# Row transposes of the FFN inputs moved from TensorE to transposing DMA

**Profile.** One profiled execution on the slowest core, in us unless ns is written; L12 is line 12 of the kernel. 1 busy time (PEld: TensorE's weight loads), 2 busy tenths in 40 slices (PEclk: granted clock), 3 DMA queues, 4 the chain that ended last, 5 costly groups with the idle time before them and its releaser, 6 DMA issues.

```text
span 1229.3 us, 18349 instructions
## 1 busy us (share of the span) xinstructions
PE 1124.0 (91%) x6145; PEld 559.3 (46%) x6145; DVE 1051.4 (86%) x2192; ACT 412.3 (34%) x706; POOL 415.9 (34%) x401
## 2 busy tenths in 40 slices
PE   5377999999998568999999999999999999999998
PEld 3142443443453224455555555555555555555554
DVE  5787988988987777988988988988988988988976
ACT  1324565555554252223223222222222222222222
POOL 4313645645642652322322222222232232132131
PEclk8787999999999789999999999999999999999999
DMA  5743434434416235010010010010010010010010
GB/s 208 248 152 98 126 125 138 131 113 141 130 64 187 57 107 186 18 43 26 29 48 26 26 51 26 26 51 26 26 51 26 26 51 26 26 44 33 17 35 18
DMA packets 65924, 91.71 MB, mean 75 GB/s; under 512 B 16984, under 2 KB 32096, under 8 KB 65632
## 3 DMA queue, kind: packets, MB, share of 16 engines
q1 hardware_dynamic: 65024, 90.20, 22.9%
q10 hardware_dynamic: 864, 1.05, 0.2%
HBM read 57.68 MB, written 19.66 MB: 63 GB/s over the span
## 4 chain that ended last, share of the span: by engine, by line
PE 59%; DVE 2%; ACT 0%; POOL 0%; issue 0%; POOLq 0%; ACTq 0%; DVEq 0%
PE bank L1426 36%; PE bank L1456 18%; PE bank L1443 3%; PE bank L1273 2%; DVE h L1568 0%; DVE ham L1552 0%; DVE h L1549 0%; DVE h L1578 0%; DVE h L1575 0%; POOL h L1395 0%; DVE hrc L1564 0%; ACT sg L1488 0%; ACT L1488 0%; DVE htl L1599 0%; DVE hrc L1566 0%
## 5 line engine op out<-in xcount | busy, mean ns | idle before, releaser
L1426 PE MATMUL bank<-gate_up,qf 128*128 128x512 f16 (+1 forms) x2304 | 473.4, 362 | 6.4 <-DVE qf L1284 2.4
L1426 PEld LDWEIGHTS bank<-gate_up,qf 128*128 128x128 f16 x2304 | 225.6, 98 | 228.3 <-issue 4.0
L1395 POOL TENSOR_TENSOR h<-h,hsn 128x512 f32<-128x512 f32 (+1 forms) x96 | 107.3, 1141 | 333.1 <-DVE hsn L1594 332.6
L1456 PE MATMUL bank<-down_w,hth 128*128 128x512 f16 x704 | 209.4, 379 | 0.0
L1488 ACT ACTIVATE sg<-bank,cgu 128x512 f32<-128x512 f32 (+1 forms) x96 | 62.6, 652 | 410.0 <-PE bank L1426 410.0
L1456 PE MATMUL bank<-down_w,htl 128*128 128x512 f16 x352 | 133.4, 379 | 0.0
L1456 PEld LDWEIGHTS bank<-down_w,hth 128*128 128x128 f16 x704 | 68.8, 98 | 69.2
L618 PE MATMUL bank<-woh,ohl 128*128 128x512 f16 x256 | 81.9, 385 | 11.5 <-DVE xr L938 8.3
L1549 DVE TENSOR_TENSOR h<-sg,bank 128x512 f32<-128x512 f32 (+1 forms) x96 | 61.5, 640 | 32.0 <-ACT sg L1488 30.6
L1578 DVE SCALAR_TENSOR_TENSOR h<-hm,h 128x512 f32<-128x512 f32 (+1 forms) x96 | 85.8, 893 | 3.3
L928 DVE TENSOR_REDUCE nm<-bank 128x4 f32<-128x512 f32 x128 | 80.6, 678 | 1.9 <-PE bank L581 1.9
(11 more groups left out here) (178 smaller groups left out, 1810.4 us busy)
## 6 DMA issues: line engine op xcount, KB each, us to landing
xc<-in_x_dram SPq DMA_DIRECT2D x8, 1024.0 KB, 5.6
qs<-qh SPq DMA_DIRECT2D x64, 128.0 KB
xr<-in_x_dram SPq DMA_DIRECT2D x8, 1024.0 KB, 5.1
x_after_attention<-xr SPq DMA_DIRECT2D x32, 256.0 KB, 2.5
xc<-x_after_attention SPq DMA_DIRECT2D x32, 256.0 KB, 3.0
yr<-x_after_attention SPq DMA_DIRECT2D x32, 256.0 KB, 2.6
out_dram<-yr SPq DMA_DIRECT2D x32, 256.0 KB, 2.0
qs<-ql SPq DMA_DIRECT2D x32, 128.0 KB
```

Of the source, the lines that this page charges most:

```text
L1395: g.tensor_tensor(blocks(hb[p][:, a:b]), blocks(hb[p][:, a:b]), per_block(hsn[:, a // BLK:b // BLK], WIDE[c] // BLK), ALU.mult).then_inc(s ...
L1426: m = mm(bank[2 * c + half][:, 0:WIDE[c]], a[:, kt, :], w[:, kt, col:col + WIDE[c]], start=n == 0, stop=n == 3 * KT - 1)
L1456: m = mm(bank[7][:], a[:, ft, :], w[:, ft, :], start=ft == 0 and n == 0, stop=ft == FT - 1 and n == 2)
```

**Starting point.**

| | before |
|---|---|
| time, median of 3 | 1232.61 us (1231.26 to 1232.92) |
| span of the profiled execution | 1229.3 us |
| mean granted clock of TensorE | 0.966 |
| TensorE busy | 1124.0 us (91%) |
| VectorE busy | 1051.4 us (86%) |
| ScalarE busy | 412.3 us (34%) |
| GpSimd busy | 415.9 us (34%) |
| mean share of the DMA engines, 700 to 900 us | 0.11 |

**Computes.**

```python
x = x + tanh(g_xattn[0]) * xattn(layernorm(x), ctx_512, ctx_512, Wq, bq, Wk, bk, Wv, bv, Wo, bo)  # 16 heads
x = x + tanh(g_ffn[0]) * ffn(layernorm(x), w_gate, w_up, w_down)

def fp4_linear(x, w):                  # both sides are rounded to FP4 in blocks of 16, with a scale for each block
    return einsum('bsk,nk->bsn', fp4_quant_dequant(x), fp4_quant_dequant(w))

def ffn(x, w_gate, w_up, w_down):      # 4096 rows of 512; the hidden width is 1408
    h = silu(fp4_linear(x, w_gate)) * fp4_linear(x, w_up)
    return fp4_linear(h, w_down)
```

**Modification.** Both kinds of transpose leave TensorE. The quantised hidden rows stay in SBUF: ScalarE copies them to f16 high halves, GpSimd subtracts for the low halves, and one DMA issued by SyncE, transposing on its way, carries all 2 x 1408 columns of a tile to a second SBUF buffer, from which the down product reads. The normalised rows of the next tile go the same way in a smaller transfer. The down product becomes one run of 33 matmuls that starts when the transfer has landed, and alternates between banks 6 and 7. Centring moves from VectorE to ScalarE (the reciprocal of the deviation goes into the block scales), the order of work on VectorE, ScalarE and GpSimd is changed to fit, and the sum with the residual is taken one tile later. Between the stages, the first tile goes the same way.

```diff
-        hl = qf[:, 0, :].bitcast(f16)
-        self.high_t, self.low_t = [hl[:, h * self.D:(h + 1) * self.D].rearrange("p (k n) -> p k n", n=self.P)
-                                   for h in range(2)]
+        self.xhl = sb("xhl", [self.P, 2, self.D], f16)
+        self.xt = [qf[:, p, :].bitcast(f16).rearrange("p (k n) -> p k n", n=self.P) for p in range(2)]
...
+    def centred(self, act, j, p, i):
+
+        act.wait_ge(self.s["l2"], self.count(j, p, 1, 1))
+        if i >= 1:
+            act.wait_ge(self.s["xl_ok"], self.count(*self.prev(j, p), 1, 1))
+        self.nc.scalar.activation(self.xq, self.y[p], ACT.Identity, bias=self.lt[:, 4:5], scale=1.0
+                                  ).then_inc(self.s["xn_ok"], 1)
+
...
-    def transposed(self, pe, j, p, i, where):
-        s, P, count, prev = self.s, self.P, self.count, self.prev
-        if i == 1:
-            pe.wait_ge(s["xt_lo"], 1)
-        elif i >= 2:
-            pe.wait_ge(s["ht_lo"], count(*prev(*prev(j, p)), self.NC, self.NC))
-        pe.wait_ge(s["xo_ok"], count(j, p, 1, 1))
-        for kt in range(self.D // P):
-            m = self.nc.tensor.transpose(self.bank[where][:, kt * P:(kt + 1) * P], self.xq[:, kt * P:(kt + 1) * P],
-                                         self.ident[:])
-        m.then_inc(s["xt_ps"], 1)
-
-    def high(self, act, j, p, where):
-        act.wait_ge(self.s["xt_ps"], self.count(j, p, 1, 1))
-        self.nc.scalar.copy(self.high_t, self.bank[where][:].rearrange("p (k n) -> p k n", n=self.P)
-                            ).then_inc(self.s["xt_hi"], 1)
-
-    def low(self, dve, j, p, where):
-        dve.wait_ge(self.s["xt_hi"], self.count(j, p, 1, 1))
-        self.nc.vector.tensor_tensor(self.low_t, self.bank[where][:].rearrange("p (k n) -> p k n", n=self.P),
-                                     self.high_t, ALU.subtract).then_inc(self.s["xt_lo"], 1)
-
-
-def ffn(nc, sb, bank, ident, ffn_gate_t, gate_up_w, w_top, w_pow, dn_rows, x1_rows, out_rows, tiles,
+    def high(self, act, j, p, i):
+        act.wait_ge(self.s["xo_ok"], self.count(j, p, 1, 1))
+        if i >= 1:
+
+            jj, pp = self.prev(j, p)
+            act.wait_ge(self.xt_dma[pp], (jj + 1) * 16)
+        self.nc.scalar.copy(self.xhl[:, 0, :], self.xq).then_inc(self.s["xh_ok"], 1)
+
+    def low(self, pool, j, p, i):
+        pool.wait_ge(self.s["xh_ok"], self.count(j, p, 1, 1))
+        if i >= 1:
+            jj, pp = self.prev(j, p)
+            pool.wait_ge(self.xt_dma[pp], (jj + 1) * 16)
+        self.nc.gpsimd.tensor_tensor(self.xhl[:, 1, :], self.xq, self.xhl[:, 0, :], ALU.subtract
+                                     ).then_inc(self.s["xl_ok"], 1)
+
+    def transposed(self, sp, j, p, i):
+
+        if i >= 2:
+            sp.wait_ge(self.s["gu_ps"], self.count(*self.prev(*self.prev(j, p)), self.NC, self.NC))
+        sp.wait_ge(self.s["xh_ok"], self.count(j, p, 1, 1))
+        sp.wait_ge(self.s["xl_ok"], self.count(j, p, 1, 1))
+        sp.dma_start_transpose(self.xt[p], self.xhl[:].rearrange("p a d -> p (a d)")).then_inc(self.xt_dma[p], 16)
...
-    hth = sb("hth", [P, FT, P], f16)
-    htl = sb("htl", [P, FT, P], f16)
+    hhl = sb("h_parts", [P, 2 * F], f16)
+    ht = sb("h_across", [P, 2 * FT, P], f16)
...
+    def parts(c):
+
+        a = 2 * 512 * c
+        return hhl[:, a:a + WIDE[c]], hhl[:, a + WIDE[c]:a + 2 * WIDE[c]]
+
+    def across(ft, h):
+
+        c, n = ft // 4, WIDE[ft // 4] // P
+        return ht[:, 8 * c + h * n + ft % 4, :]
...
+            def h_transposed(j, p, i):
+                if i >= 1:
+                    sp.wait_ge(s["dn_ps"], count(*prev(j, p), 1, 1))
+                sp.wait_ge(s["hh_ok"], count(j, p, NC, NC))
+                sp.wait_ge(s["hl_ok"], count(j, p, NC, NC))
+                sp.dma_start_transpose(ht[:], hhl[:]).then_inc(ht_dma[0], 16)
+
             def body(j, p, i):
                 if i + 2 <= last:
                     sp.wait_ge(s["xn_ok"], count(j, p, 1, 1))
                     tiles.load(sp, j + 1, p)
+                if i >= 1:
+                    h_transposed(*prev(j, p), i - 1)
                 if i >= 2:
                     store(*prev(*prev(j, p)))
+                if i < last:
+                    tiles.transposed(sp, *nxt(j, p), i + 1)
+                if i >= 2:
                     sp.wait_ge(s["out_dma"], count(*prev(*prev(j, p)), 16, 16))
                 sp.dma_start(yr[p][:], x1_rows[bass.ds((j * 2 + p) * P, P), :]).then_inc(yr_in[p], 16)
...
-            def h_back(j, p):
+            def h_back(j, p, c):
+                a, b = c * 512, c * 512 + WIDE[c]
                 pool.wait_ge(s["hsn_ok"], count(j, p, 1, 1))
-                for c in range(NC):
-                    a, b = c * 512, c * 512 + WIDE[c]
-                    pool.wait_ge(s["hq_ok"], count(j, p, NC, c + 1))
-                    g.tensor_tensor(blocks(hb[p][:, a:b]), blocks(hb[p][:, a:b]),
-                                    per_block(hsn[:, a // BLK:b // BLK], WIDE[c] // BLK), ALU.mult
-                                    ).then_inc(s["ho_ok"], 1)
+                pool.wait_ge(s["hq_ok"], count(j, p, NC, c + 1))
+                g.tensor_tensor(blocks(hb[p][:, a:b]), blocks(hb[p][:, a:b]),
+                                per_block(hsn[:, a // BLK:b // BLK], WIDE[c] // BLK), ALU.mult
+                                ).then_inc(s["ho_ok"], 1)
+
+            def h_low(j, p, i, c):
+                a, b = c * 512, c * 512 + WIDE[c]
+                high, low = parts(c)
+                pool.wait_ge(s["hh_ok"], count(j, p, NC, c + 1))
+                g.tensor_tensor(low, hb[p][:, a:b], high, ALU.subtract).then_inc(s["hl_ok"], 1)
+
+            def h_parts(j, p, i, ahead=None):
+                h_back(j, p, 0)
+                h_back(j, p, 1)
+                h_low(j, p, i, 0)
+                h_back(j, p, 2)
+                if ahead is not None:
+                    tiles.rstd(pool, *ahead)
+                h_low(j, p, i, 1)
+                h_low(j, p, i, 2)
 
             def body(j, p, i):
+                if i >= 1:
+                    h_parts(*prev(j, p), i - 1, nxt(j, p) if i < last else None)
+                else:
+                    tiles.rstd(pool, *nxt(j, p))
                 if i < last:
-                    tiles.rstd(pool, *nxt(j, p))
                     tiles.scaled(pool, *nxt(j, p))
                     tiles.back(pool, *nxt(j, p))
-                h_back(j, p)
+                    tiles.low(pool, *nxt(j, p), i + 1)
 
             run_tiles(pool, body)
+            h_parts(NT // 2 - 1, 1, last)
...
             def gate_up(j, p, i, c):
 
+                if c == 0:
+                    pe.wait_ge(xt_dma[p], (j + 1) * 16)
                 if i >= 1:
                     pe.wait_ge(s["h_ok"], count(*prev(j, p), NC, c + 1))
+                xt = tiles.xt[p]
                 for half in range(2):
                     n = 0
                     for kt in range(KT):
-                        for a, w in ((xth, guh), (xth, gul), (xtl, guh)):
-                            if c == 0 and half == 0 and kt == 0:
-                                if a is xtl:
-                                    pe.wait_ge(s["xt_lo"], count(j, p, 1, 1))
-                                elif w is guh:
-                                    pe.wait_ge(s["xt_hi"], count(j, p, 1, 1))
+                        for a, w in ((kt, guh), (kt, gul), (KT + kt, guh)):
                             col = half * F + c * 512
-                            m = mm(bank[2 * c + half][:, 0:WIDE[c]], a[:, kt, :], w[:, kt, col:col + WIDE[c]],
+                            m = mm(bank[2 * c + half][:, 0:WIDE[c]], xt[:, a, :], w[:, kt, col:col + WIDE[c]],
                                    start=n == 0, stop=n == 3 * KT - 1)
                             n += 1
                 m.then_inc(s["gu_ps"], 1)
 
-            def h_transposed(j, p, i, c, where=6):
-                if where != 6:
-                    pe.wait_ge(s["h_ok"], NC * NT)
-                elif c == 0:
-                    if i < last:
-                        pe.wait_ge(s["xt_lo"], count(*nxt(j, p), 1, 1))
-                    else:
-                        pe.wait_ge(s["ht_lo"], count(*prev(j, p), NC, NC))
-                else:
-                    pe.wait_ge(s["ht_lo"], count(j, p, NC, c))
-                pe.wait_ge(s["ho_ok"], count(j, p, NC, c + 1))
-                for k in range(WIDE[c] // P):
-                    m = nc.tensor.transpose(bank[where][:, k * P:(k + 1) * P],
-                                            hb[p][:, c * 512 + k * P:c * 512 + (k + 1) * P], ident[:])
-                m.then_inc(s["ht_ps"], 1)
-
-            def down(j, p, i, f0, f1):
-                if f0 == 0 and i >= 1:
-                    pe.wait_ge(s["out_ok"], count(*prev(j, p), 1, 1))
-                if f0 == 0 and i == 0:
+            def down(j, p, i):
+                if i >= 2:
+                    pe.wait_ge(s["out_ok"], count(*prev(*prev(j, p)), 1, 1))
+                if i == 0:
```

(150 more changed lines are left out.)

9 lines of the change are left out of this document (3 added, 6 removed).

**Predicted.** TensorE was taken to stay the bound of the FFN stage: 1232.6 - 51 (transposes) + 8 (last tile) + 4 (first tiles) + 5 (tight chain) = 1198.6, say 1198 us, range 1180 to 1290.

**Effect.** New time over old: 1.0498, so slower.

| | before | after |
|---|---|---|
| time, median of 4 | 1232.76 us (1231.26 to 1233.13) | 1293.79 us (1293.63 to 1294.47) |
| ratio, 95% interval | | 1.0498 [1.0483, 1.0513] |
| span of the profiled execution | 1229.3 us | 1292.7 us |

The kernel became 5.0% slower. Most of it is in the even run of tiles: tile 1 starts its gate and up matmuls at 491.73 us before and at 494.87 after, tile 31 at 1192.87 before and at 1245.22 after. So 30 tiles took 701.1 us before and 750.4 after, a pitch of 23.4 against 25.0 us, 49 us in all; 3 us came ahead of them, and the stretch from there to the end grew from 36.4 to 47.5 us, 11 more. (These sum to 63 us, the distance of the two profiled executions; the medians lie 61 us apart.)

The account below looks back on a forecast made before the run.

Parts of the forecast that it names:

- TensorE's saving: FFN stage: 15 transposes a tile leave TensorE, about 1.65 us a tile, 51 us over 31 tiles.
- TensorE stays the bound: FFN stage: TensorE, busy 199.85 of 200 us before, would still set the time, as the transfer fits.
- GpSimd gets four subtractions more, off the path: FFN stage: about 1.1 us each, GpSimd from 6 to about 10.5 us a tile, without delaying the tile.
- VectorE's relief of 3.1 us a tile: FFN stage: VectorE loses three subtractions of halves, that of x and the normalising, some 3.1 us a tile.
- where the new chain through GpSimd and back to VectorE is tight: FFN stage: an allowance of 5 us in all for delay in that chain.
- The transfer's time: Hidden rows' transfer, 721 KB a tile: 2.3 us at the queue's rate, about 5 us with landing.
- its fit: Low halves ready about 6 us into the next tile's matmuls, data wanted at 14.3: about 8 us for the transfer.
- The rival of the prediction: Transfer as 2,816 packets at 69 ns, near 15 us; down product waits 3.5 us a tile; about 1305 us; slower overall 0.35.
- The ends: Last tile's halves and transfer lie bare, about 8 us more; the first tiles wait some 4 us longer.

**Why the prediction was wrong.**

The prediction was 1198 us (1180 to 1290), with a gain of 34 us; the kernel took 1293.8 us, 61 us more than before. **The main cause is a loop through the in-order queues of VectorE, ScalarE and GpSimd, at 25.0 us a tile, in which VectorE stands still twice a tile (2.2 and 1.2 us, where it was 0.7 and 0.8 before) behind work that the change put ahead of what it needs.** Moving GpSimd's reciprocal deviation ahead of one subtraction and one scaling brought 1293.8 down to 1257.5 us; moving ScalarE's third SiLU ahead of a magnitude (an absolute value that it takes) as well gave 1217.0 us, below the 1233 us of before, with every instruction and transfer still there.

- **TensorE's saving was sized rightly and could not be had.** 15 transposes at 1.65 us a tile, 51 us in all, did leave it. But the step "TensorE stays the bound" failed: its busy time fell from 199.85 to 178.95 of 200 us, and the pitch rose from 23.4 to 25.0 us. That lost 49 us where the prediction had a gain of 51, less 5 allowed for a tight chain. By estimate VectorE would need 21.6 us even with its waits gone (20.6 of work, 1.0 of short gaps), no less than TensorE for a tile's 105 matmuls (14.3 and 7.1 us, start to start).
- **"GpSimd gets four subtractions more, off the path" failed.** Its load was forecast well (10.5 us a tile; 10.8 measured), its place was not. With the subtractions cut to 16 columns the kernel took 1232.9 us: they cost 61 us, through the place of the first one ahead of the deviation and through what they do to VectorE. GpSimd was busy 43% of the time, and the rest was no slack, as another engine waited for an instruction that stood behind the new work in its queue.
- **VectorE's relief of 3.1 us a tile was eaten.** Its busy time went from 20.9 only to 20.6 us a tile. The second rounding step rose from a mean of 893 to 1,385 ns, three times a tile, 1.5 us; the scale step of 32 columns from 181 to 1,125 ns and its companion, which scales the reciprocals, from 173 to 447 ns, 1.2 us together. These are the steps that run beside GpSimd. The two small ones also take a factor for each row in place of a constant, but that is worth little: with GpSimd's subtractions cut to 16 columns they took 241 ns each. With VectorE's row scale put one rounding later, one rounding step was 0.69 us again and the kernel took 1277.5 us. The Trainium skill, SBUF — State Buffer, "Who interferes with whom", says that a VectorE instruction with two SBUF inputs contends with a GpSimd instruction that reads SBUF, and that a tensor-by-scalar step can do so in its two-port mode. The trace agrees: the same 512-wide step takes 0.69 us with GpSimd idle and 1.43 us with GpSimd at work. What came first mattered: a 384-wide rounding step that started at 799.58 us, 0.16 us ahead of GpSimd's scaling back, kept its 0.55 us, and the next one of the same width, started at 800.16 beside it, took 1.30. (Before, a step like the first one began 0.04 us behind GpSimd once, at 1214.49 us, and took 1.43.)
- **The allowance of 5 us for "where the new chain through GpSimd and back to VectorE is tight" named the right place and mis-sized it.** The chain was noted and not walked, instruction by instruction, through each queue. The reordering that opens it is worth 36.3 us, and with ScalarE's SiLU, a second such place, 76.8 us.
- **The transfer's time was estimated rightly, its fit was not.** 5 us was forecast and 5.2 us measured for 721 KB. But the low halves were put at about 6 us into the next tile's matmuls, and the transfer was issued 9.8 to 12.6 us in, so it landed behind the 14.3 us at which the down product wants it. Even with both reorderings it was issued about 10.1 us in, and TensorE waited 0.9 us. This wait did not set the time: with the transfer left out the kernel took 1289.5 us, the pitch unchanged. The rival of the prediction, rows of 256 bytes as packets, had the packets right: the profile's page counts 124,929 more under 512 bytes, 3,904 a tile, where the two transfers of a tile have 3,840 such rows. Its price was wrong: the queue's share grew by 2,550 us of engine time, 20 ns for each of these packets, not 69. So slower came about at a time near to that rival's 1305 us, but by another way; that the two are near is chance. The Trainium skill, Advanced Engine Details and Errata, "X-Bar Transpose (TRN2)", expects 350 to 400 GB/s of such transfers. Here the 721 KB took 5.2 us from issue to landing, 139 GB/s, and the smaller transfer, 262 KB, 2.8 us. By estimate from the two, the 459 KB between them moved at 191 GB/s, so the transfers of this case stayed below the page's figure.
- **The ends were sized about right:** 3.1 us later at the second tile and 11.1 us more behind the start of the last, against 4 and 8 us. Of the 11.1, 2.5 are the last down product, which took 9.84 us instead of 7.30 after TensorE had stood idle for 12.45.

With the first reordering alone VectorE's waits fell by 1.1 us a tile and its busy time by 0.3, as the scale step also fell from 1.12 to about 0.75 us; most of those 36 us are thus the wait. What stays open is whether VectorE's remaining wait of 1.0 us a tile can be removed, and at what time VectorE's own work or TensorE's would then bound the stage; neither was tried.

**What to carry to other kernels.**

Before work is moved off the bounding engine, add up the next engine's round trip through all queues, in order, with each instruction that stands ahead of the one it needs: here VectorE at 20.9 of 23.4 us had 2.5 us of room, 1.5 of it already spent on waits for the same two engines, and two misplaced instructions made 3.4 of those. An engine that waits for a new DMA has not thereby been shown to be bound by it: take the DMA away, and see whether the wait goes or moves. Put what another engine waits for first in its queue, and count a VectorE step like the second rounding at about twice its time (0.69 and 1.43 us here) wherever it will start while GpSimd is at work.

**What the runs showed of the hardware that was not expected.**

The second rounding step before and after (min, median, max ns, 600 to 1200 us):

```profile
L1578 DVE SCALAR_TENSOR_TENSOR h<-hm,h x78: 691/693/1299, 603.1 to 1192.3; 128x512 f32<-128x512 f32 x52, 128x384 f32<-128x384 f32 x26
```

```profile
L1608 DVE SCALAR_TENSOR_TENSOR h<-hm,h x74: 1294/1429/1432, 598.6 to 1199.5; 128x512 f32<-128x512 f32 x49, 128x384 f32<-128x384 f32 x25
```

Before, the two 512-wide steps of a tile ran alone, 693 ns at the median, and the 384-wide one took 1.30 us beside GpSimd's scaling back; after, GpSimd has work beside all three of a tile, and none of the 74 took under 1,294 ns. A VectorE step of only 32 columns (the scale step) took 1.13 us in the kernel after, more than a 512-wide step alone, and 0.24 us with GpSimd's subtractions cut to 16 columns.

TensorE's wait for the transfer now and then also costs clock. One down product of 33 matmuls after 3.40 us of idle time, and the mean granted clock of that stretch and of one after a wait of 1.71 us:

```profile
564.21 8.98 PE L1491 MATMUL bank<-down_w,h_across 128*128 128x512 f16 x33 [3.40 <-DMA h_across<-h_parts]
```

```profile
564.20:573.10 8.90, 8.89 (x34) 0.81 0.33 89
813.70:820.90 7.20, 7.14 (x34) 1.00 0.38 112
```

The one took 8.98 us at a mean granted clock of 0.81 (part of it at the lower level of 1.2 GHz, the rest at 2.4), the other 7.30 us at 1.00. Behind each such long product the next wait was 1.7 us in place of 3.4, and the transfers were still issued every 25.0 us: TensorE made this up from its idle time.
